# VectorE's instruction order in the first stage of a four-stage graph network kernel

### What does this kernel compute?

```python
for l in range(L):
    m_left  = h @ W_left[l].T
    m_right = h @ W_right[l].T
    u_left  = (h @ m_left^T)  / sqrt(H)
    u_right = (h @ m_right^T) / sqrt(H)
    u = u_left * triu(adj) + u_right * swapaxes(triu(adj, 1))
    e = exp(u) * adj
    attention = e / (sum(e, axis=2) + 1e-10)
    ctx = attention @ (h @ W_lin[l].T + b_lin[l])
    h = relu((ctx - mean) / (std + 1e-3) * ln_a[l] + ln_b[l])
x = layernorm(x + h)
```

### Which lines change?

VectorE's list of a first-stage visit is put into another order; every operation stays the same. The first bank is emptied ahead of the closing sums (it stood behind the bias), so that the statistics stand directly behind the bias; the fourth bank is emptied ahead of `output`; and the score mask stands ahead of `open_lo`, the next input's low part.

```diff
                 done = k < 2 and not first(it)
+                take_lo(0, v)
                 if has_prev:
                     close_sums(v - 1)
                     add_bias(pl, v - 1)
-                take_lo(0, v)
-                if has_prev:
                     close_stats(v - 1)
                 take_lo(1, v)
                 if has_prev:
@@
                 take_lo(2, v)
                 if done:
                     out_stats(it - 1, k)
+                take_lo(3, v)
                 if 0 < k < 3 and not first(it):
                     output(it - 1, k - 1)
-                take_lo(3, v)
+                mask_scores(it, k, v)
                 if has_next:
                     open_lo(nl, np_, v + 1)
-                mask_scores(it, k, v)
                 mask_exps(k, v)
                 split_exps(v)
                 take_lo(4, v)
```

### What did one profiled run look like?

One profiled execution on the slowest core, in us unless ns is written; L12 is line 12 of the kernel. 1 busy time (PEld: TensorE's weight loads), 2 busy tenths in 40 slices (PEclk: granted clock), 3 DMA queues, 4 the chain that ended last, 5 costly groups with the idle time before them and its releaser, 6 DMA issues. The chain is left out here.

```text
span 2992.8 us, 67557 instructions
## 1 busy us (share of the span) xinstructions
PE 2874.5 (96%) x21632; PEld 2775.5 (93%) x21632; DVE 2390.2 (80%) x5894; ACT 1932.6 (65%) x4979; POOL 1455.9 (49%) x1442
## 2 busy tenths in 40 slices
PE   8999999999997999999999996999999997999997
PEld 7999999999996999999999996898998996999997
DVE  6777877877877787887887886788788786899998
ACT  4444444444444667677676674888888886777776
POOL 1323323323322554554554552556556554677776
PEclk9999999999998999999999997999999998999998
DMA  4011011010012011011011011111111111121211
GB/s 139 29 47 37 28 51 33 28 54 30 28 55 78 27 38 35 26 37 35 26 37 35 26 36 36 57 49 48 38 49 42 44 49 49 53 74 61 74 61 57
DMA packets 124270, 137.39 MB, mean 46 GB/s; under 512 B 8113, under 2 KB 124081, under 8 KB 124209
## 3 DMA queue, kind: packets, MB, share of 16 engines
q1 hardware_dynamic: 124208, 136.62, 14.6%
HBM read 82.06 MB, written 54.53 MB: 46 GB/s over the span
## 5 line engine op out<-in xcount | busy, mean ns | idle before, releaser
L150 PE MATMUL g_pj<-g_w_hi,g_h_hi 128*128 128x384 f32 x2112 | 732.6, 347 | 1.9 <-DVE g_v_lo L1167 0.9
L150 PE MATMUL g_pj<-g_w_hi,g_h_lo 128*128 128x384 f32 x2112 | 712.5, 337 | 0.0
L150 PE MATMUL g_pj<-g_w_lo,g_h_hi 128*128 128x384 f32 x2112 | 484.6, 337 | 0.0
L150 PEld LDWEIGHTS g_pj<-g_w_hi,g_h_hi 128*128 128x128 f32 x2112 | 397.6, 188 | 4.2 <-issue 1.7
L150 PEld LDWEIGHTS g_pj<-g_w_hi,g_h_lo 128*128 128x128 f32 x2112 | 397.8, 188 | 0.0
L150 PEld LDWEIGHTS g_pj<-g_w_lo,g_h_hi 128*128 128x128 f32 x2112 | 379.1, 187 | 0.0
L954 POOL TENSOR_TENSOR g_own<-g_vself,g_bself 128x384 f32<-128x384 f32 x192 | 193.1, 1011 | 232.0 <-ACT g_bself L1021 162.0
L1614 ACT ACTIVATE mh_e_s<-mh_a_s,mh_nb 128x128 f32<-128x128 f32 x768 | 297.1, 393 | 1.8 <-DVE mh_nb L1704 1.8
L150 PE MATMUL g_pj<-g_h_hi,g_w_hi 128*128 128x256 f32 x1152 | 288.8, 280 | 1.8 <-ACT g_h_hi L407 1.8
L150 PE MATMUL g_pj<-g_h_hi,g_w_lo 128*128 128x256 f32 x1152 | 288.9, 280 | 0.0
L1015 ACT ACTIVATE g_v_hi<-g_pj 128x384 fp32r<-128x384 f32 x384 | 184.2, 484 | 117.2 <-PE g_pj L150 116.9
(11 more groups left out here) (191 smaller groups left out, 8209.2 us busy)
## 6 DMA issues: line engine op xcount, KB each, us to landing
x<-o SPq DMA_DIRECT2D x96, 384.0 KB, 2.8
xin<-x SPq DMA_DIRECT2D x96, 384.0 KB, 3.5
xin<-in_x SPq DMA_DIRECT2D x32, 384.0 KB, 3.6
out_x<-o SPq DMA_DIRECT2D x32, 384.0 KB, 2.8
adjin<-in_adj SPq DMA_DIRECT2D x64, 128.0 KB, 3.2
adjin<-adj_t SPq DMA_DIRECT2D x64, 128.0 KB, 3.1
adj_t<-g_adj_t SPq DMA_DIRECT2D x32, 128.0 KB, 1.8
raw<-in_L_gnn_W_left SPq DMA_DIRECT2D x3, 576.0 KB, 4.7
```

Of the source, the lines that this page charges most:

```text
L150: last = pe.matmul(out, a, b, start=(first and i == 0), stop=(close and i == len(products) - 1))
```

### What were the times without the change?

| | before |
|---|---|
| time, median of 3 runs | 2993.74 us (2992.24 to 2993.89) |
| the profiled execution's own time | 2994.61 us |
| its span | 2992.8 us |
| granted TensorE clock, mean | 0.984 |
| busy: PE (TensorE's products) | 2874.5 us, 96% of the span |
| busy: PEld (TensorE's weight loads) | 2775.5 us, 93% |
| busy: DVE (VectorE) | 2390.2 us, 80% |
| busy: ACT (ScalarE) | 1932.6 us, 65% |
| busy: POOL (GpSimd) | 1455.9 us, 49% |
| steady stretch of the first stage, 75 to 675 us: PE, DVE busy | 590.11 us, 474.91 us |

### Faster or slower?

New time over old: 0.9958, so close to no change.

The changed kernel takes 2980.86 us (median of 5, 2979.63 to 2981.39) against 2993.58 us before: ratio 0.9958 with a 95% interval of 0.9944 to 0.9973, 12.7 us less. The profiled execution took 2980.30 us, its span 2978.5 us. Most of the time was saved inside the first stage: in the profiled executions, whose spans differ by 14.3 us, the last closing product of the stage starts at 898.90 us instead of 911.20, 12.3 us sooner.

The account below looks back on a forecast made before the run. The prediction took TensorE to set the pace in the first stage. Its terms, -16.5 + 8 - 1, gave about -9.5 us, so 2984.5 us, range 2977 to 2992.

Parts of the forecast that it names:

- The wait ahead of cx: First stage, visits ahead of layer-1 inputs: mask first starts masked exponentials about 0.7 us sooner, removing TensorE's stall, 16.5 us off.
- The low part comes late: First stage, products with the next input's low part: 0.13 us of new stall in each of about 60 visits, 8 us.
- The first bank: VectorE, first stage: emptying it early fills a gap, closing sums 0.2 us later, statistics no longer queue; 1 us gained.
- The strongest way to the other side: Low part late by 0.4 us in every visit: 24 us paid against 16.5 gained, 3001 us; chance of slower 0.07.

### Why was the prediction right, and which of its terms were mis-sized?

**The main cause.** The kernel became 12.7 us faster (2993.58 to 2980.86 us) because two waits of TensorE in the first stage shrank: the one ahead of the closing product cx (exponentials times values), and the one ahead of the transposes of the normed input tn. With the score mask alone moved ahead of the next input's low part, the kernel took 6.2 us less than before; with the first bank alone emptied ahead of the closing sums, 6.6 us less. The prediction said 9.5 us less, from the first cause almost alone. Below, a stretch is the mean time from the start of one part of TensorE's visit to the start of the next, over 30 visits; a wait shows as a stretch that is longer than that of the same work elsewhere.

**The wait ahead of cx goes: right.** The prediction said that VectorE held the score mask back behind a low part that itself waited for ScalarE, and that with the mask first the masked exponentials would start 0.7 us sooner and the 16.5 us of idle weight loading ahead of cx would go. They started 0.71 us sooner after the scores (2.07 us instead of 2.78), and the wait went. Counted by the stretches it was a little more: projection 0 and cx ahead of layer-1 inputs held 0.54 + 0.08 us of waiting, 18.5 us in 30 visits (2.65 against 2.11 us, and 1.14 against 1.06), since the wait also stretched the first cx product.

**The low part comes late: right, with 8 us for 10.3.** The prediction put 0.13 us of new stall on each of 60 visits. The runs showed 0.13 us ahead of layer-1 inputs (2.24 against 2.11) and 0.22 ahead of layer-0 inputs (2.33 against 2.11 us): 3.8 + 6.5 us. The step that was too small: it reckoned from a visit ahead of a layer-1 input alone and let the low part end 2.10 us after the scores (321.45 to 323.55). Ahead of layer-0 inputs the low part is made by two operations, 1.01 us for 0.96, and in half of those visits the mask starts 0.15 us after the scores, for 0.05; in the other half the sum behind the mask takes 0.48 us on average, for 0.42. The changed kernel's VectorE and TensorE in a visit ahead of a layer-0 input show that chain:

```profile
305.34 0.69 DVE L497 TENSOR_TENSOR g_um<-g_us,g_masks 128x512 f32<-128x512 f32 x1 [1.38 <-PE g_us L150]
306.06 0.43 DVE L499 TENSOR_TENSOR g_ua<-g_um 128x256 f32<-128x256 f32 x1
306.40 1.01 DVE L488 TENSOR_TENSOR g_h_lo<-g_tp,g_h_hi 128x384 fp32r<-128x384 f32 x2
```

```profile
304.67 0.52 PE L150 MATMUL g_us<-g_g_lo,g_h_hi 128*128 128x256 f32 x3
...
307.47 0.62 PE L150 MATMUL g_pj<-g_h_lo,g_w_hi 128*128 128x256 f32 x3
```

The scores end at 305.19, the low part at 307.41, and the products that need it start at 307.47. VectorE idled 1.38 us ahead of the mask. ScalarE had the high part ready at 304.31, so the 1.01 us of the low part would just have fitted in ahead of the mask at 305.34. The run that put the old order back ahead of layer-0 inputs alone took 2975.49 us, 5.4 us less than the changed kernel, and projection 0 was back at 2.11 us: the price is real, and was paid there for nothing.

**The first bank: the term that was mis-sized most.** The prediction counted 1 us for emptying it ahead of the closing sums. It reckoned that the closing sums would start 0.2 us later and the statistics gain little more than that. The stretches show 4.3 us: projection 3 ahead of layer-1 inputs, which ends when the normed input tn is ready, went from 1.82 to 1.68 us, and alone the move was worth 6.6 us. VectorE of the kernel before, from the closing sums to the normed input:

```profile
312.58 0.16 DVE L523 COPY g_den_s<-g_cx 128x2 f32<-128x2 f32 x1 [1.00 <-PE g_cx L150]
...
314.01 0.68 DVE L514 TENSOR_TENSOR g_g_lo<-g_pj,g_g_hi 128x512 fp32r<-128x512 f32 x1
314.61 1.01 DVE L537 BATCH_NORM_STATS2 g_stats<-g_cn 128x6 f32<-128x384 f32 x2
...
317.44 0.87 DVE L552 TENSOR_SCALAR g_tn<-g_cn,g_mv,g_rr 128x384 f32<-128x384 f32 x2
```

and of the changed kernel:

```profile
309.82 0.69 DVE L514 TENSOR_TENSOR g_g_lo<-g_pj,g_g_hi 128x512 fp32r<-128x512 f32 x1 [0.46 <-ACT g_g_hi L420]
310.43 0.15 DVE L523 COPY g_den_s<-g_cx 128x2 f32<-128x2 f32 x1
...
312.06 1.08 DVE L537 BATCH_NORM_STATS2 g_stats<-g_cn 128x6 f32<-128x384 f32 x2
...
314.96 0.87 DVE L552 TENSOR_SCALAR g_tn<-g_cn,g_mv,g_rr 128x384 f32<-128x384 f32 x2
```

Before, VectorE idled 1.00 us for cx and then did the bank's 0.68 us on the way to tn. Afterwards most of the bank's work is done in that idle time, and from the closing sums to the start of tn it takes 4.53 us instead of 4.86. The bank still holds the closing sums up by about 0.2 us, so from the end of cx (309.88 + 0.34 = 310.22, before 312.21 + 0.34 = 312.55) to the end of tn it is 5.61 us instead of 5.76: 0.15 us a visit. With the statistics ahead but the bank's work left on the way behind them, the 4.86 us stayed as they were, and the kernel took 2997.10 us, 3.5 us more than before: it is the idle time put to use that pays, not the place of the statistics. Nor is it that projection 3 gets its bank sooner: before, the bank was empty at 314.69 us, and projection 3, which uses it next, started at 316.62.

**The sum.** By the stretches, -18.5 + 10.3 - 4.3 - 0.3 (scores) is -12.8 us, measured -12.7. That the prediction came as near as it did is partly chance: it had the gain ahead of cx 2.0 us too small and the price of the low part 2.3 us too small, and these two misses cancel. What is left, 3.2 us, is nearly all the first bank (4.3 us where 1 us was counted). The strongest way to the other side, a low part late by 0.4 us in every visit, did not come about: 0.22 and 0.13 us.

**What stays open.** The move of the fourth bank ahead of the output was not run alone. The output is in the list only in visits ahead of layer-1 inputs, and there the stretches of projection 0, cx and projection 3 are, to 0.01 us, those of the runs without this move (2.24 against 2.23, 1.07 against 1.06, and 1.69 against 1.68 us where cx came on time), so no effect of it is seen. The two parts do not add up wait by wait. The bank alone takes 5.7 us from projection 3, in the changed kernel 4.3, because in half of the visits of that run a late cx left VectorE time to finish the bank before it. The mask alone costs 8.8 us ahead of layer-0 inputs, in the changed kernel 6.5, because the sum behind the mask took 0.62 us in half of the visits, not 0.48; what makes this sum longer is not known.

The Trainium skill (Perfetto Trace Analysis, Identifying the Most-Contended Engine) says that the products' busy share is no measure of how near TensorE is to its limit, since products are pipelined, and that the weight loads' share is better. The trace agrees: the changed kernel has its products busy for 600.00 of 600 us, and the kernel with the mask first only ahead of layer-1 inputs, which is 5.4 us faster, also 600.00, while the weight loads went from 589.55 to 593.10 us:

```profile
75.00:675.00 600.00, 600.00 (x4536) 593.10 (x4535) 489.85 (x1277) 289.85 (x550) 185.92 (x177) 1.00 0.13 39
```

The Trainium skill (the same page, Optimization Strategy) also says that a gap which repeats on the busiest engine can mean that there is too little SBUF or PSUM for the next tile. Here it did not: the 30 nearly equal gaps ahead of cx went by order alone, with the same buffers.

### What carries over to other kernels?

Where one engine's list of instructions feeds another engine in several places, find for each place which operation ends last, and put work that nobody awaits yet into the idle time ahead of a wait, not behind it. Such an order is right for one kind of step and wrong for another: here the mask first paid ahead of inputs that come late and cost 0.22 us a visit ahead of inputs that come early, so decide it for each kind. Read rows of each kind of step before you size a cost. Count a stall from start to start of the parts, because a row of idle time leaves out what is hidden in overlapping products.

### What was not expected of the hardware?

From the modelled end of the last score product to the start of the mask that waited for it there are, in the changed kernel, 0.13 us in the visits k = 1 (k counts the four kinds of visit, 0 to 3) and 0.15 us in the visits k = 0 (318.99 to 319.12 us, 305.19 to 305.34 us), but only 0.04 us in the visits k = 2 and k = 3 (277.71 to 277.75 us, 291.41 to 291.45 us). In the kernel before, the copy of the sums started 0.03 us after the modelled end of the last cx product (312.55 to 312.58 us). Within one kind of visit the distance repeats to about 0.01 us; why the kinds differ was not tried. So a chain that goes from TensorE to VectorE can't be reckoned from one visit to better than about 0.1 us, which is as much as the stalls that were in question here, unless each kind of visit is read by itself.
